# Q's softmax sum as a seventeenth column in attend, and the scaling after the transposed output

## The diff under test

`attend` multiplies each token's Q by a context with 17 columns, of which the last is ones, so that its output carries the sum over the exponentials of Q. Q is not divided: ACT writes the exponential straight into the buffer that is transposed. DVE transposes 17 columns of output, takes the reciprocal of the seventeenth, and POOL multiplies the transposed output by it (`divide_o`). `sums` and the division remain for K. The output of `attend` now lies in two banks (pair 3), and tile 2's projections and the spare bank move to other banks; the wait of `linear(0)` for the rotated Q of tile 2 becomes one of `attend(0)`. ACT writes the ones at the start of the kernel.

```diff
-        C4 = sb("C4", [P, TB, TH, D, TL])
+        C4 = sb("C4", [P, TB, TH, D + 1, TL])
+        o_sums = [sb(f"o_sums{i}", [P, D + 1, U * HEADS]) for i in range(2)]
-        QB, CT, OT, W = banks[2:6]
-        SPARE = banks[7]
+        QB, CT, SPARE, W = banks[2:6]
+        OT = pairs[3]
...
             def attend(t):
                 if t.t:
-                    pe.wait_ge(o_done, t.t)
+                    pe.wait_ge(o_turned, t.t)
+                else:
+                    pe.wait_ge(rot_done[Q], 3)
...
-                        out = OT[tb * SQ:(tb + 1) * SQ, s * TB * D:(s + 1) * TB * D].rearrange("p (b e) -> p b e", b=TB)
+                        at = s // (S // 2) * BANK + s % (S // 2) * TB * (D + 1)
+                        out = OT[tb * SQ:(tb + 1) * SQ, at:at + TB * (D + 1)].rearrange("p (b e) -> p b e", b=TB)
...
             def linear(t):
                 if t.t:
                     pe.wait_ge(w_done, t.t)
                 else:
-                    pe.wait_ge(rot_done[Q], 3)
+                    pe.wait_ge(rot_done[KEY], 3)
+                    pe.wait_ge(vt_done, 3)
...
+            act.wait_ge(zeros_done, ZEROS)
+            act.wait_ge(ones_done, 1)
+            for g in range(TB):
+                rows = slice(g * SQ, (g + 1) * SQ)
+                act.activation(C4[rows, g, :, D, :], ones[rows, 0:SQ].rearrange("p (a b) -> p a b", b=TL), ACT.Copy)
...
             def exp(t, w):
                 act.wait_ge(sub_done[w], t.t + 1)
-                act.activation(E[w][t.t % 2][:], RA[w][t.t % 2][:], ACT.Exp).then_inc(exp_done[w], 1)
+                if w == Q:
+                    if t.t >= 2:
+                        act.wait_ge(qt_done, t.t - 1)
+                    out = QZ[t.t % 2][:, :, 0:U + 1:2, :].rearrange("p m u n -> p u m n")
+                    act.activation(out, RA[w][t.t % 2][:].rearrange("p u (m n) -> p u m n", n=D), ACT.Exp).then_inc(exp_done[w], 1)
+                else:
+                    act.activation(E[t.t % 2][:], RA[w][t.t % 2][:], ACT.Exp).then_inc(exp_done[w], 1)
...
             def transpose_q(t):
-                dve.wait_ge(div_done[Q], t.t + 1)
+                dve.wait_ge(exp_done[Q], t.t + 1)
...
             def transpose_o(t):
                 if t.t >= 2:
-                    dve.wait_ge(lin_done, t.t - 1)
+                    dve.wait_ge(o_done, t.t - 1)
                 dve.wait_ge(o_sum, t.t + 1)
-                dve.transpose(o_sb[t.t % 2][:].rearrange("p e u h -> p e (u h)"),
-                              OT.rearrange("p (t e) -> p e t", e=D)).then_inc(o_done, 1)
+                out = o_sums[t.t % 2]
+                half = TB * S // 2 * (D + 1)
+                heads = OT[:].rearrange("p (k n) -> p k n", k=2)[:, :, 0:half].rearrange("p k (t e) -> p e k t", e=D + 1)
+                dve.transpose(out[:].rearrange("p e (k t) -> p e k t", k=2), heads).then_inc(o_turned, 1)
+                dve.wait_ge(o_turned, t.t + 1)
+                dve.reciprocal(o_rtotal[:, t.t % 2], out[:, D]).then_inc(o_rsum, 1)
...
-            sums(first, Q)
...
-                    sums(n1, KEY)
+                    sums(n1)
...
                 transpose_o(t)
-                if n1:
-                    sums(n1, Q)
...
+            def divide_o(t):
+                if t.t >= 2:
+                    pool.wait_ge(lin_done, t.t - 1)
+                pool.wait_ge(o_rsum, t.t + 1)
+                i = t.t % 2
+                pool.tensor_tensor(o_sb[i][:].rearrange("p e u h -> p e (u h)"), o_sums[i][:, 0:D],
+                                   o_rtotal[:, i].unsqueeze(1).to_broadcast([P, D, U * HEADS]), ALU.mult).then_inc(o_done, 1)
...
-                    each(divide, n1)
+                    divide_k(n1)
+                divide_o(t)
```

More of the change, by code:

```diff
@@ L114, in build @@
         XQ = [sb("XQ0", [P, CH, N])[:], TS[:]]
-        RA, RB, E = ([[sb(f"{n}{w}{i}", [P, U, C]) for i in range(2)] for w in (Q, KEY)] for n in ("RA", "RB", "E"))
-        peak, total, rtotal = (sb(n, [P, 2, 2, U, HEADS]) for n in ("peak", "total", "rtotal"))
+        RA, RB = ([[sb(f"{n}{w}{i}", [P, U, C]) for i in range(2)] for w in (Q, KEY)] for n in ("RA", "RB"))
+        E = [sb(f"E{i}", [P, U, C]) for i in range(2)]
+        peak = sb("peak", [P, 2, 2, U, HEADS])
+        total, rtotal = (sb(n, [P, 2, U, HEADS]) for n in ("total", "rtotal"))
+        o_rtotal = sb("o_rtotal", [P, 2, U * HEADS])
         KZ = [sb(f"KZ{i}", [P, D, U + 1, HEADS]) for i in range(2)]
@@ L132, in build @@
         L1 = [banks[b * 4:(b + 1) * 4] for b in range(B)]
-        QB, CT, OT, W = banks[2:6]
-        SPARE = banks[7]
-        kv_pair = [pairs[3 if t.t == 2 else 0] for t in TILES]
-        q_bank = [W if t.t == 2 else QB for t in TILES]
+        QB, CT, SPARE, W = banks[2:6]
+        OT = pairs[3]
+        kv_pair = [pairs[2 if t.t == 2 else 0] for t in TILES]
+        q_bank = [banks[6] if t.t == 2 else QB for t in TILES]
         KV = [pair[:].rearrange("p (u w n) -> p u w n", u=U, w=2) for pair in kv_pair]
@@ L161, in build @@
         exp_done = (sem("expq_done"), sem("expk_done"))
-        sum_done = (sem("sumq_done"), sem("sumk_done"))
-        rsum_done = (sem("rsumq_done"), sem("rsumk_done"))
-        div_done = (sem("divq_done"), sem("divk_done"))
+        sum_done, rsum_done, div_done = sem("sum_done"), sem("rsum_done"), sem("div_done")
+        o_turned, o_rsum = sem("o_turned"), sem("o_rsum")
         kt_done, qt_done = sem("kt_done"), sem("qt_done")
@@ L348, in _ @@
                 if t.t == 0:
-                    keep_clock(2, OT)
+                    keep_clock(2, banks[7])
                 if t.t == LAST:
@@ L426, in spread_context @@
                     rows = slice(cg * SQ, (cg + 1) * SQ)
-                    last = act.activation(C4[rows, cg].rearrange("p a e b -> p a b e"),
+                    last = act.activation(C4[rows, cg, :, 0:D].rearrange("p a e b -> p a b e"),
                                           CT[rows, :].rearrange("p (s b e) -> p b s e", s=S, b=TB),
@@ L628, in peaks, with sums @@
                 dve.tensor_reduce(peak[:, t.t % 2, w], softmax_axis(RA[w][t.t % 2], w), AX.X, ALU.max).then_inc(peak_done[w], 1)
[L630 to L634, removed]
+            def sums(t):
+                dve.wait_ge(exp_done[KEY], t.t + 1)
+                dve.tensor_reduce(total[:, t.t % 2], softmax_axis(E[t.t % 2], KEY), AX.X, ALU.add).then_inc(sum_done, 1)
+                dve.wait_ge(sum_done, t.t + 1)
+                dve.reciprocal(rtotal[:, t.t % 2], total[:, t.t % 2]).then_inc(rsum_done, 1)
             def transpose_v(t):
@@ L644, in transpose_k @@
                     dve.wait_ge(ctx_sum, t.t - 1)
-                dve.wait_ge(div_done[KEY], t.t + 1)
+                dve.wait_ge(div_done, t.t + 1)
                 for u in range(U):
@@ L696, in _ @@
             gn_fold(EV["conv1", 1])
-            sums(first, KEY)
+            sums(first)
             gn_end(EV["conv1", 1])
             rotate(second, KEY)
-            sums(first, Q)
             rotate(second, Q)
@@ L786, in rows, with spread @@
                 return a.rearrange("p u (m n) -> p u m n", n=D)
-            def spread(a, t, w):
-                return a[:, t.t % 2, w].unsqueeze(3).to_broadcast(shape)
+            def spread(a):
+                return a.unsqueeze(3).to_broadcast(shape)
             def add(t, w):
@@ L798, in sub, with divide_k @@
                 ra = rows(RA[w][t.t % 2][:])
-                pool.tensor_tensor(ra, ra, spread(peak, t, w), ALU.subtract).then_inc(sub_done[w], 1)
-            def divide(t, w):
-                pool.wait_ge(rsum_done[w], t.t + 1)
+                pool.tensor_tensor(ra, ra, spread(peak[:, t.t % 2, w]), ALU.subtract).then_inc(sub_done[w], 1)
+            def divide_k(t):
+                pool.wait_ge(rsum_done, t.t + 1)
                 if t.t >= 2:
-                    pool.wait_ge(qt_done if w == Q else kt_done, t.t - 1)
+                    pool.wait_ge(kt_done, t.t - 1)
                 i = t.t % 2
-                out = (QZ if w == Q else KZ)[i][:, :, 0:U + 1:2, :].rearrange("p m u n -> p u m n")
-                pool.tensor_tensor(out, rows(E[w][i][:]), spread(rtotal, t, w), ALU.mult).then_inc(div_done[w], 1)
+                pool.tensor_tensor(KZ[i][:, :, 0:U + 1:2, :].rearrange("p m u n -> p u m n"), rows(E[i][:]),
+                                   spread(rtotal[:, i]), ALU.mult).then_inc(div_done, 1)
+            def divide_o(t):
[5 more added lines that the diff above has]
+                                   o_rtotal[:, i].unsqueeze(1).to_broadcast([P, D, U * HEADS]), ALU.mult).then_inc(o_done, 1)
             def residual(t):
@@ L827, in _ @@
             gn(EV["conv1", 1])
-            divide(first, KEY)
+            divide_k(first)
             add(second, KEY)
-            divide(first, Q)
             add(second, Q)
```

## The program it belongs to

```python
qkv = (_gn(x) tokens @ w_qkv.T).reshape(b, n, 16, 3 * 16)   # 16 heads, d = e = 16
q, k, v = jnp.split(qkv, 3, axis=-1)
q = softmax(rope(q), axis=-1) * d ** -0.5   # over the 16 channels of a head
k = softmax(rope(k), axis=-2)               # over the 16 heads
context = jnp.einsum('bnhd,bnhe->bnde', k, v)     # one 16 x 16 matrix per token
o = jnp.einsum('bnhd,bnde->bnhe', q, context)
x = x + einsum('bchw,oc->bohw', o transposed, w_lin) + b_lin
```

## Baseline

| from the page of the profile | PE | DVE | ACT | POOL |
|---|---|---|---|---|
| busy us (share of the span) | 239.4 (90%) | 219.4 (82%) | 138.5 (52%) | 150.0 (56%) |
| share of the chain that ended last | 56% | 15% | 12% | 3% |

### One profiled run, no edit

How to read it: one execution, slowest core, us unless ns; L and a number is a source line. 1 busy time by engine, 2 the same in 40 slices (tenths; PEclk the granted TensorE clock), 3 DMA queues, 4 the chain that set the end, 5 groups by cost and what they waited for, 6 DMA issues and landing times.

```text
span 267.1 us, 7448 instructions; the slowest of 8 cores (265.7 to 267.1 us)
## 1 busy us (share of the span) xinstructions
PE 239.4 (90%) x3154; PEld 145.3 (54%) x3154; DVE 219.4 (82%) x472; ACT 138.5 (52%) x231; POOL 150.0 (56%) x146
## 2 busy tenths in 40 slices
PE   0889999999999899999998499999985999989784
PEld 0347554454564757567483367585643576575452
DVE  2584968999997679999999968999998598999832
ACT  1022030167017658695682935685838286875840
POOL 9101016135371757768676547667776478697771
PEclk9999999998888888888888778888886889999999
DMA  6965360041000000000000000000010011010112
GB/s 159 294 166 110 110 199 0 0 104 56 0 0 2 2 1 4 4 0 2 2 2 0 0 4 0 2 2 4 2 39 0 2 43 40 2 42 3 41 42 79
DMA packets 5248, 10.45 MB, mean 39 GB/s; under 512 B 736, under 2 KB 2784, under 8 KB 5216
## 3 DMA queue, kind: packets, MB, share of 16 engines
q1 hardware_dynamic: 5216, 9.98, 12.8%
HBM read 7.88 MB, written 2.10 MB: 37 GB/s over the span
## 4 chain that ended last, share of the span: by engine, by line
PE 56%; DVE 15%; ACT 12%; issue 9%; POOL 3%; DMA 3%; SPq 0%; ACTq 0%; DVEq 0%; POOLq 0%
PE pair L290 19%; PE pair L280 10%; PE pair L329 8%; PE pair L304 6%; PE pair L248 6%; ACT C L427 5%; PE pair L317 4%; ACT V L417 4%; PE pair L255 3%; DMA XR<-xr 3%; ACT E L407 2%; DVE KT L647 2%; DVE total L632 1%; DVE x_bn L508 1%; DVE RA L618 1%
## 5 line engine op out<-in xcount | busy, mean ns | idle before, releaser
L290 PE MATMUL pair<-wq_sb,XN 128*128 128x512 f32 x128 | 69.0, 689 | 0.0
L427 ACT ACTIVATE C<-pair 32x512 f32<-32x512 f32 x64 | 40.5, 633 | 53.6 <-PE pair L304 53.0
L794 POOL TENSOR_TENSOR RA<-RA,RB 128x512 f32<-128x512 f32 x32 | 40.5, 1276 | 17.4 <-DVE RB L620 17.4
L799 POOL TENSOR_TENSOR RA<-RA,peak 128x512 f32<-128x512 f32 x32 | 34.0, 1063 | 19.5 <-DVE peak L628 19.5
L290 PEld LDWEIGHTS pair<-wq_sb,XN 128*128 128x128 f32 x128 | 26.4, 215 | 30.5 <-issue 29.0
L417 ACT ACTIVATE V<-VT 32x512 f32<-32x512 f32 x64 | 40.2, 628 | 1.1
L329 PE MATMUL pair<-o_sb,wl_sb 128*128 128x256 f32 x128 | 36.2, 432 | 1.6 <-ACT lin_sb L439 1.6
L379 ACT ACTIVATE XN<-X,norm 128x256 f32<-128x256 f32 (+1 forms) x36 | 21.8, 659 | 27.8 <-DVE norm L492 27.8
L255 PE MATMUL pair<-ones 128*128 128x512 f32 x50 | 26.7, 676 | 7.5 <-DMA XR<-xr 7.5
L329 PEld LDWEIGHTS pair<-o_sb,wl_sb 128*128 128x128 f32 x128 | 25.6, 211 | 8.0 <-ACT lin_sb L439 2.4
L407 ACT ACTIVATE E<-RA 128x512 f32<-128x512 f32 x32 | 20.2, 632 | 18.3 <-POOL RA L799 17.9
(11 more groups left out here) (63 smaller groups left out, 342.2 us busy)
## 6 DMA issues: line engine op xcount, KB each, us to landing
XR<-xr SPq DMA_DIRECT2D x8, 306.0 KB, 8.3
X<-x SPq DMA_DIRECT2D x4, 512.0 KB, 6.6
y<-lin_sb SPq DMA_DIRECT2D x7, 256.0 KB, 2.7
wq_sb<-wq SPq DMA_DIRECT2D x2, 768.0 KB, 5.0
w_sb<-w SPq DMA_DIRECT2D x1, 640.0 KB, 8.5
wl_sb<-wl SPq DMA_DIRECT2D x2, 256.0 KB, 5.5
w_sb<-w SPq DMA_DIRECT2D x1, 256.0 KB, 2.8
rope_sb<-rope SPq DMA_DIRECT2D x1, 256.0 KB, 5.7
```

Of the source, the lines that this page charges most:

```text
L290: last = pe.matmul(kv_pair[t.t][:, u * BANK:(u + 1) * BANK], XN[t.batch][:, k, t.j * C + u * P:t.j * C + (u + 1) * P], wq_sb[:, t.layer, k ...
L427: last = act.activation(C4[rows, cg].rearrange("p a e b -> p a b e"), CT[rows, :].rearrange("p (s b e) -> p b s e", s=S, b=TB), ACT.Copy, ...
L794: pool.tensor_tensor(ra, ra, RB[w][t.t % 2][:], ALU.add).then_inc(add_done[w], 1)
L799: pool.tensor_tensor(ra, ra, spread(peak, t, w), ALU.subtract).then_inc(sub_done[w], 1)
```

## Forecast, written ahead of the run

PE was taken to bound most tiles, so DVE's savings count only where its order holds PE. The terms -1.4 - 1.9 - 1.3 + 1.2 + 0.7 + 0.2 = -2.5 us gave 266.4 us, range 263.8 to 268.7.

## On the chip

Change in run time: +1.1%.

The kernel became slower by about 1.1%: 272.8 us median of 4 runs (272.56 to 272.95) against 269.65 us (268.87 to 271.82) before, a ratio of 1.011 with a 95% interval of 1.0069 to 1.0152. The profiled execution took 272.56 us, its span on the slowest core is 270.7 us. PE is busy for 242.0 us (239.4 before), DVE for 210.1 (219.4), ACT for 141.4 (138.5), POOL for 153.5 (150.0). So DVE was relieved as planned, and the time still rose.

The account below looks back on a forecast made before the run.

Parts of the forecast that it names:

- the latency at the end: Behind the last `attend`: transpose, reciprocal and POOL's product take 2.2 us with handovers, partly covered by dummy matmuls; 1.2 us longer.
- `linear` of tile 14: In tile 14, `linear` may wait 0.2 us for POOL.
- The way to the second `context`: From tile 0: K's transpose comes some 2 us sooner, of which dummy matmuls ahead of `context` allow PE perhaps 1.4 us.
- The two passages to new statistics: Where Q's sum was in the chain, DVE goes on about 0.95 us sooner each; 1.9 us won in the sum.
- The last tiles: Q's sum leaves the chain there too, then POOL's division of K limits; about 1.3 us won in all.
- The column: One column in seventeen on `attend`, 4% of the span in the chain, costs at most 0.7 us.
- The way to the slower side: POOL's product falls behind K's division and residual; `linear` waits about 0.4 us in each of 16 tiles (6.4 us): 272.8 us.

## Review

### Why the prediction was wrong

The main cause of the slowdown is the last two tiles, where nothing covers POOL's new product. From the last `attend` to the end the cores take 11.74 us in place of 7.77. With reciprocal and product left out of the last tile alone, the stretch is 7.75 us and the kernel 269.06 us, level with before (0.9998); left out of the last two tiles, the kernel is at 267.74 us (0.994 of before). So the two products at the end cost about 5.1 us (272.8 - 267.74), and the rest of the change is worth about 1.6 (269.32 - 267.74), with the scaling of two tiles left out and not replaced.

- **What was left out: POOL's order at the end, 2.0 us.** The forecast of 266.4 us counted only how long the new steps take before the last `linear` (the output projection). It did not ask what stands behind the new instruction in POOL's queue: `last_x` (2.30 us) and the residual and store of tile 14, which had run while the last `attend` was prepared and ran. POOL waited 7.20 us for the reciprocal in front of them. With these two put ahead of the product, and nothing else changed, the end shrinks from 11.74 to 9.75 us and the kernel to 271.33 us.
- **What was too small: the latency at the end, 1.2 us forecast, 2.0 measured.** From the last `attend` to the last `linear` it took 2.18 us before and 4.14 after. The forecast had transpose, reciprocal and product in 2.2 us with handovers, of which two dummy matmuls cover 1.05. The trace has 2.81 us from the end of `attend`: 0.75, 0.35 and 1.26 us of work, and 0.12, 0.03, 0.15 and 0.15 us between the steps and before `linear`. So the handovers are 0.45 us, where the forecast left under 0.1, and the product is 0.2 us longer: it was priced as the division that it replaces (1.06 us), but runs as long as POOL's addition of two full operands. Another 0.15 us is the last `attend` itself, 1.33 us in place of 1.18.
- **`linear` of tile 14, 0.2 us forecast, 1.1 measured.** In the last tiles there is no projection between `attend` and the next `linear`, so the same latency is exposed there, and DVE's and POOL's work for K of tile 15 stands ahead of it: this `linear` waited 1.97 us for POOL's product. Without the product in the last two tiles the stretch is 1.1 us shorter on the mean of the cores: 0.8 us at an equal clock, and the rest from three cores whose granted clock had fallen to 0.50.
- **The way to the second `context`, 1.4 us forecast, 0.74 measured.** K's transpose did come sooner, but the forecast let PE follow it by 1.4 us. PE had waited only 0.86 us for it there, and more it could not win. After the change the transpose ends at 86.41 us, and PE's dummy matmuls behind the first `attend` hold that `context` until 87.37. The sum of Q that fell away ahead of the first `context` bought nothing: its start is the same within the spread of the cores (77.83 and 78.08 us).
- **The two passages to new statistics, 1.9 us forecast, 1.47 measured** in their own tiles (0.72 and 0.75): the mechanism was right, DVE no longer waits for Q's exponential. PE's waits for K's transpose there fell from 1.20 and 1.22 us to 0.40 and 0.38; the column costs 0.07 in each (11.69 us without it).
- **The last tiles, 1.3 us forecast:** PE's two waits for K's transpose there, 0.74 and 0.52 us, did go, but contexts 11 to 14 gave only 0.50 us. The column takes 0.24 of it back (31.30 us without it), and `attend` of tile 13 has a new wait of 0.24 us; the rest is not taken apart.
- **The column, at most 0.7 us forecast, 1.3 measured** by a run without it (271.45 us). The forecast had `attend` in the chain at 4% of the span and one column in seventeen of it. But a full tile loses its 0.08 us on PE whether or not the chain goes through its `attend`, and ACT's copies were not in the sum. In the full tiles this ate what the shorter DVE gave: four of them took 45.26 us before and 45.21 after, and 44.90 without the column.
- **The way to the slower side** that was named gives the measured time of 272.8 us by chance, by another path: POOL's product behind K's division and the residual in every tile, and a wait of 0.4 us of `linear` in each of 16. The trace has such waits in two tiles, 3.7 us in all. In tile 14 the product did stand behind K's division, but for 0.15 us only; in the tiles before it the product is done while PE projects.

Not settled: the tile after each passage differs by +0.22 and +0.03 us on the mean of the cores, but no part of the change is held to account for it, because the cores differ more among themselves, with the granted clock. In the second of them (context 10 to 11) all eight took 15.8 us before. After the change three cores, whose clock stayed at 0.81, took 14.6 us; one, whose clock lay at 0.50 (1.2 GHz) for 3.4 us as on all eight before, 15.9; and four, whose clock lay there for 6.8 us, 16.7 to 16.8. PE had stood idle for 3.0 us for the new image's input in that stretch, before the change and after it. Why the cores part there is open. The start up to the first `context`, +0.25 us, lies within the spread of the cores (77.5 to 79.1 us after the change); the four other runs have means of 77.81 to 78.05.

### What to carry to other kernels

When a step moves from before a product to behind it, the same work changes from one that a pipeline hides to one that its last tiles expose; price it in the last tiles first. When an instruction that waits late is put into an engine's queue, list what stands behind it there: here two ready pieces of work behind one waiting product cost as much as the product's own latency. A kernel that keeps the old form in the last two tiles might keep most of the gain of about 1.6 us; that was not tried, and the old form's division and sum in those tiles would cost some of it.

### What the runs showed of the hardware

POOL's time for 128x512 in float32 depends on how the second operand repeats (section 5 of the page after the change):

```profile
L813 POOL TENSOR_TENSOR RA<-RA,RB 128x512 f32<-128x512 f32 x32 | 40.5, 1274 | 20.6 <-DVE RB L638 20.6
L818 POOL TENSOR_TENSOR RA<-RA,peak 128x512 f32<-128x512 f32 x32 | 33.9, 1061 | 20.1 <-DVE peak L646 20.1
...
L833 POOL TENSOR_TENSOR o_sb<-o_sums,o_rtotal 128x512 f32<-128x512 f32 x16 | 20.4, 1273 | 16.9 <-DVE o_rtotal L687 16.7
```

With one value for 16 neighbouring elements (`peak`) it takes 1061 ns; with 32 values that run along the innermost axis and repeat over an outer one (`o_rtotal`), 1273 ns, as with a second full operand (1274). It is not multiplying that costs: Q's division before the change, also a product, with one value for 16 neighbours, took 1058 ns. Nor is it DVE's work beside it: the last product took 1.26 us with DVE idle. The Trainium skill, "GPSIMD Engine Reference", section "3.1 Elementwise — side-by-side cycle accounting", puts the cost of two-input operations down to the two inputs sharing a read port, at about 2.6 cycles an element; by its 1.2 GHz that is an estimate of 1.11 us for 512 elements, between the two measured times. That a repeated operand saves reads is not stated there, and the measured times decide.

ACT's copy of 512 elements on 32 partitions into the context takes 663 ns where a token's row has 17 columns and 633 where it has 16, with the same source and the same inner step. The Trainium skill, "SBUF — State Buffer", section "Door 1: The DMA port swizzle (why `[64,N]` ≈ `[32,N]`)", says that the memory works in lines of 16 bytes and that going to a new line costs; a row of 17 columns with two tokens interleaved is 136 bytes, no multiple of that. Whether that is the cause no run here shows.
